# First layer's attention: queries and keys in two float32r halves, score products on two row halves of the array

## The chip, the cores and the metric

The kernel runs on the 8 NeuronCores of one Trainium2 chip, two dies of four cores. The metric is the device time of the slowest core in microseconds. Each core has a matrix engine (TensorE: PE, its weight loads PEld), VectorE (DVE), ScalarE (ACT), GpSimd (POOL) and a queue that issues DMAs (SyncE, SP). The engines run their own programs and meet only at semaphores.

## The reference, cut to what matters

Four layers follow each other; in each, attention and a feed-forward branch read the same normed input, and `x = x + attention * silu(ffn)`. Only the first layer's attention is touched: 1024 tokens a core, 16 heads of 8 numbers each.

```python
qkv = input_sequence @ w_qkv
q, k, v = jnp.split(qkv, 3, axis=-1)
q = q * SCALE
scores = jnp.einsum('bhqd,bhkd->bhqk', q, k)
weights = jax.nn.softmax(scores, axis=-1)
ctx = jnp.einsum('bhqk,bhkd->bhqd', weights, v)
return ctx @ w_out
```

## The kernel before, in words

Every core holds one batch element and computes the whole first layer for it. `layer0` norms the input, and then one block (the projection block) makes queries and keys transposed (128 numbers down, 1024 tokens across) and the values. ACT keeps each of the four query and key chunks twice, in float32 and as bfloat16; DVE (`Split.part_steps`, L199 to L203) takes from the difference a middle and a low bfloat16 part; SP (L212) stores the six parts to DRAM. DVE also turns the feed-forward weights into numbers here (L1530 to L1534). The block ends when the stores have landed and every engine has arrived.

`attention_twice_phase` is the next block. Each score is computed twice. A head has 8 tiles of 128 queries by 1024 keys. First **the scores** (L1231, rows 0 to 71 of a stack: 8 numbers x 3 query parts x 3 key parts): two matmuls of 512 columns a tile into a pair of PSUM banks, of which there are two, and DVE takes the maximum of each query row (L1310). When a head's 8 maxima are there, POOL splits them into three bfloat16 parts (L1190 to L1196), PE turns them (L1240), ACT copies them (L1367), and SP puts them as rows 72 to 74 into the second stack by a DMA (L1170). Then **the turned scores** (L1250, 75 rows, keys down, queries across) come out less their maximum, again two matmuls of 512 columns a tile, each into the one bank of its half; ACT takes the exponential (L1357); and **the weighted sum** (L1264) multiplies by the values. It is a float32 product of four 32-column strips, two instructions a strip, 256 columns each: 8 instructions a tile. Even and odd tiles add into different halves of the output bank. At a head's end ACT keeps 512 columns of it (L1362), PE turns it in four transposes (L1274), DVE adds the halves in four reductions (L1318), inverts the denominator (L1322) and scales (L1326).

The order is written out by hand, the same counter on every engine. PE's step n is: turned scores of tile n-16, left half; scores of tile n, both halves; turned scores of n-16, right half; weighted sum of tile n-18; then what falls due of turning maxima and output. A turned matmul waits for the exponential of the tile before in its bank, a score matmul for the maximum two tiles back, the exponential for its turned matmul. SP loads the stacks of both kinds for each head from DRAM (L1156, 72 rows of 2 KB each), ahead by one head, in the order first stack, second stack, wait for the copied maxima, max rows. Ahead of step 16 `warm_up` (L1467, called at L1279) issues nine float32 matmuls on the identity whose output nobody reads (18 instructions).

Of the kernel before, what the change touches and what calls it, by code (L numbers as in the profile page):

```python
# [5 lines left out]
ALU = mybir.AluOpType  # L6
ACT = mybir.ActivationFunctionType
AX = mybir.AxisListType
F32 = mybir.dt.float32
BF16 = mybir.dt.bfloat16  # L10
U8, U16 = mybir.dt.uint8, mybir.dt.uint16
I32 = mybir.dt.int32

P = 128
# [17 lines left out]
STACK = PART_ROWS * NPART  # L32

# [144 lines left out]
class Split:  # L178
# [35 lines left out]
    def store_count(self):  # L214
        return 16 * NPART * len(self.halves)

# [871 lines left out]
def attention_twice_phase(c, tag, q_dram, k_dram, vh, heads_out):  # L1088
# [3 lines left out]

    nc = c.nc
    PAIRS = HB // 2
    TILES = 2 * UT
    ALL = HB * UT
    NP = 4  # L1100
    ROWS = STACK
    FULL = ROWS + NPART
    FOUR = S // 4
    with ExitStack() as ctx:
        qa, ka, qb, kb = [[c.sb(ctx, f"{tag}_{s}{j}", [FULL, S], BF16) for j in range(2)] for s in ("qa", "ka", "qb", "kb")]
        v = [c.sb(ctx, f"{tag}_v{j}", [P, UT, QUAD], F32) for j in range(2)]
        probsT = [c.sb(ctx, f"{tag}_probsT{j}", [P, S], F32) for j in range(NP)]
        ident = c.sb(ctx, f"{tag}_ident", [P, P], BF16)
        negmax = [c.sb(ctx, f"{tag}_negmax{j}", [P, UT], F32) for j in range(2)]
        none = c.sb(ctx, f"{tag}_none", [P, UT], F32)  # L1110
        max_rest = c.sb(ctx, f"{tag}_max_rest", [P, UT], F32)
        max_parts = c.sb(ctx, f"{tag}_max_parts", [P, NPART * UT], BF16)
        max_rows = c.sb(ctx, f"{tag}_max_rows", [NPART * UT, P], BF16)
        out_parts = [c.sb(ctx, f"{tag}_out_parts{j}", [P, CH], F32) for j in range(2)]
        sums = c.sb(ctx, f"{tag}_sums", [P, UT, DH + 1], F32)
        recip = c.sb(ctx, f"{tag}_recip", [P, UT], F32)
        made_once = c.sem(ctx, f"{tag}_made_once")
# [14 lines left out]
        summed = c.sem(ctx, f"{tag}_summed")  # L1132
# [8 lines left out]
        def real(n, count):  # L1141

            return 0 <= n < count

        def every_pair(engine, pair):
            pair(0)
            pair(1)
            for i in range(2, PAIRS - 1):
                pair(i)
            pair(PAIRS - 1)  # L1150
            pair(PAIRS)

        @block.sync
        def _(sp):
            def load(dst, stack, loaded):
                sp.dma_start(dst[0:ROWS, :], stack).then_inc(loaded, 16)  # L1156

            def first_stacks(head, j):
                at, row = head, head * DH
                after(sp, scores_ready, UT * (head - 1))  # L1160
                load(qa[j], query_stack(q_dram, at), a_loaded[j])
                load(ka[j], key_stack(k_dram, row), a_loaded[j])

            def second_stacks(head, j):
                at, row, kept = head, head * DH, head + 1
                after(sp, turned_ready[1], UT * (head - 1))
                load(qb[j], query_stack(q_dram, at), b_loaded[j])
                load(kb[j], key_stack(k_dram, row), b_loaded[j])
                sp.wait_ge(max_kept, kept)
                sp.dma_start(qb[j][ROWS:FULL, :], max_rows[:, :]).then_inc(rows_loaded, 16)  # L1170

            def pair(i):
                for j in range(2):
                    head = 2 * i + j
                    if real(head + 1, HB):
                        first_stacks(head + 1, 1 - j)
                    if real(head - 1, HB):
                        second_stacks(head - 1, 1 - j)

            first_stacks(0, 0)  # L1180
            sp.wait_ge(made_once, 4)
            every_pair(sp, pair)

        @block.gpsimd
        def _(pool):
            def split_max(head, j):
                done = 4 * head
                pool.wait_ge(maxed, UT * (head + 1))
                after(pool, max_turned, head)
                nc.gpsimd.tensor_tensor(max_parts[:, 0:UT], negmax[j][:, :], none[:, :], ALU.add).then_inc(max_split, 1)  # L1190
                pool.wait_ge(max_split, done + 1)
                nc.gpsimd.tensor_tensor(max_rest[:, :], negmax[j][:, :], max_parts[:, 0:UT], ALU.subtract).then_inc(max_split, 1)
                pool.wait_ge(max_split, done + 2)
                nc.gpsimd.tensor_tensor(max_parts[:, UT:2 * UT], max_rest[:, :], none[:, :], ALU.add).then_inc(max_split, 1)
                pool.wait_ge(max_split, done + 3)
                nc.gpsimd.tensor_tensor(max_parts[:, 2 * UT:3 * UT], max_rest[:, :], max_parts[:, UT:2 * UT], ALU.subtract)\  # L1196
                    .then_inc(max_split, 1)

            def values(head, j):
                after(pool, pv_done, UT * (head - 1))  # L1200
                nc.gpsimd.tensor_copy(v[j][:, :, 0:DH], vh[:, 0, bass.ds(head * UT * DH, UT * DH)]
                                      .rearrange("p (t d) -> p t d", t=UT)).then_inc(v_ready, 1)

            def pair(i):
                for j in range(2):
                    head = 2 * i + j - 1
                    if real(head, HB):
                        split_max(head, 1 - j)
                        values(head, 1 - j)

            for j in range(2):
                nc.gpsimd.memset(kb[j][2 * QUAD:FULL, :], 1.0).then_inc(made_once, 1)
            pool.wait_ge(made_once, 2)
            for j in range(2):
                nc.gpsimd.memset(v[j][:, :, :], 0.0).then_inc(made_once, 1)
            nc.gpsimd.tensor_copy(ident[:, :], c.ident[:, :]).then_inc(made_once, 1)
            nc.gpsimd.memset(none[:, :], 0.0).then_inc(made_once, 1)
            pool.wait_ge(made_once, 6)
            for j in range(2):
                nc.gpsimd.memset(v[j][:, :, DH:DH + 1], 1.0).then_inc(made_once, 1)  # L1220
            every_pair(pool, pair)

        @block.tensor
        def _(pe):
            def scores(i, s):
                n, j, u = TILES * i + s, s // UT, s % UT
                if u == 0:
                    pe.wait_ge(a_loaded[j], 16 * 2 * (i + 1))
                after(pe, maxed, n - 1)
                for h in range(2):  # L1230
                    last = nc.tensor.matmul(score_bank[s % 2][:, h, :], qa[j][0:ROWS, u * P:(u + 1) * P],  # L1231
                                            ka[j][0:ROWS, h * CH:(h + 1) * CH], start=True, stop=True)
                last.then_inc(scores_ready, 1)

            def turn_max(head):
                if head == 0:
                    pe.wait_ge(made_once, 5)
                pe.wait_ge(max_split, 4 * (head + 1))
                after(pe, summed, 4 * (head - 2))
                nc.tensor.matmul(side_bank[0:NPART * UT, 0:P], max_parts[:, :], ident[:, :], start=True, stop=True)\  # L1240
                    .then_inc(max_turned, 1)

            def scores_turned(i, s, h):

                n, j, t = TILES * (i - 1) + s, s // UT, s % UT
                if t == 0 and h == 0:
                    pe.wait_ge(b_loaded[j], 16 * 2 * i)
                    pe.wait_ge(rows_loaded, 16 * (2 * (i - 1) + j + 1))
                after(pe, probs_ready[h], n)
                nc.tensor.matmul(turned_bank[h], kb[j][:, t * P:(t + 1) * P], qb[j][:, h * CH:(h + 1) * CH],  # L1250
                                 start=True, stop=True).then_inc(turned_ready[h], 1)

            def weighted(n, s, head, h):

                j, t = s // UT, s % UT
                if t == 0 and h == 0:
                    pe.wait_ge(v_ready, head + 1)
                    if head < 2:
                        pe.wait_ge(made_once, 8)
                    after(pe, out_kept, head)  # L1260
                pe.wait_ge(probs_ready[h], n + 1)
                cols = slice(t % 2 * FOUR, (t % 2 + 1) * FOUR)
                for x in (2 * h, 2 * h + 1):
                    done = nc.tensor.matmul(out_bank[x * QUAD:(x + 1) * QUAD, cols], v[j][:, t, :],  # L1264
                                            probsT[s % NP][:, x * FOUR:(x + 1) * FOUR], start=(t == 0), stop=(t == UT - 1))
                if h:
                    done.then_inc(pv_done, 1)

            def turn_out(head, j):
                pe.wait_ge(out_kept, head + 1)  # L1270
                after(pe, summed, 4 * head)
# [5 lines left out]
            def pair(i):  # L1277
                if i == 1:
                    warm_up(c, out_bank, 9)  # L1279
# [1307 lines left out]
```

## Time and profile before

| what | us |
|---|---|
| median of three runs (lowest, highest) | 1118.8 (1113.14, 1125.94) |
| profiled execution, span of the slowest core (core 7) | 1119.3 |
| spans of the eight cores | 1096.4 to 1119.3 |
| first layer's attention block, first load issued to last scaling | 33.75 to 265.6 |

The profiled execution has no time of its own beside its span; the span starts with the first instruction and ends with the last, and lies 0.5 us above the median of the runs. In the rows a line number is that of the kernel before; a tile's name stands without its layer's number. A busy PE is modelled to the end of each matmul's latency, so the distance between two starts says more than a duration.

### The profile page before, as it was taken

The numbers are of one execution on the slowest core, as the hardware profiler recorded it, in microseconds if no ns is written. First come the engines' busy times: TensorE is split into PE (matmuls) and PEld (weight loads), VectorE is DVE, ScalarE is ACT, GpSimd is POOL, SyncE is SP. The second block draws the span as 40 slices with busy tenths as digits, with TensorE's granted clock in tenths as the row PEclk, the third lists the DMA queues.
The fourth block names the chain that finished last, engine by engine and source line by source line (L and its number), as shares of the span: only waits on it lengthen the run. The fifth ranks groups of instructions, "written<-read, shape, count | busy, mean of one in ns | idle before, by whom it ended". The sixth has DMA issues, their size and how long they took to land. (4 is left out here: it accounts for less than half of the span.)

```text
span 1119.3 us, 19012 instructions; the slowest of 8 cores (1096.4 to 1119.3 us)
## 1 busy us (share of the span) xinstructions
PE 897.7 (80%) x7106; PEld 500.8 (45%) x7106; DVE 679.0 (61%) x1147; ACT 586.0 (52%) x1139; POOL 158.6 (14%) x340
## 2 busy tenths in 40 slices
PE   3499999998924379889999999998749536888858
PEld 2033333334412125555555555555526424666646
DVE  2677888851006185755667656771244656999954
ACT  2067787775204156755678756775324224444422
POOL 0100100000000200100000100010000006666600
PEclk9599999999976556987899978999769867999979
DMA  2211111102862575755567755731000032111100
GB/s 55 83 49 44 49 54 47 47 22 81 200 173 76 159 233 173 208 173 167 167 202 247 220 167 167 229 117 56 0 1 1 1 95 61 47 46 47 36 1 5
DMA packets 117179, 112.09 MB, mean 100 GB/s; under 512 B 20688, under 2 KB 104704, under 8 KB 117088
## 3 DMA queue, kind: packets, MB, share of 16 engines
q1 hardware_dynamic: 115024, 110.36, 32.9%
q8 instruction: 57, 0.93, 0.4%
q10 hardware_dynamic: 2064, 0.52, 0.2%
q14 instruction: 34, 0.28, 0.1%
HBM read 64.72 MB, written 45.91 MB: 99 GB/s over the span
## 5 line engine op out<-in xcount | busy, mean ns | idle before, releaser
L1310 DVE TENSOR_REDUCE l_att_negmax<-psum 128x1 f32<-128x1024 f32 x128 | 155.8, 1224 | 44.7 <-PE psum L1231 44.6
L1357 ACT ACTIVATE l_att_probsT<-psum 128x512 f32<-128x512 f32 x256 | 148.8, 597 | 45.7 <-PE psum L1250 43.9
L992 DVE TENSOR_REDUCE l_att_negmax<-psum 128x1 f32<-128x1024 f32 x128 | 156.7, 1224 | 4.4
L1036 ACT ACTIVATE l_att_probsT<-psum 128x512 f32<-128x512 f32 x172 | 103.2, 602 | 52.3 <-PE psum L883 47.4
L990 DVE TENSOR_TENSOR psum<-psum,l_att_bias 128x256 f32<-128x256 f32 (+1 forms) x128 | 53.0, 414 | 110.2 <-PE psum L862 83.2
L1250 PE MATMUL psum<-l_att_qb,l_att_kb 75*128 75x512 bf16 x256 | 97.5, 384 | 0.3
L1231 PE MATMUL psum<-l_att_ka,l_att_qa 72*128 72x512 bf16 x256 | 83.2, 409 | 15.5 <-DMA l_att_ka<-l_k_dram 13.3
L1264 PE MATMUL psum<-l_att_probsT,l_att_v 128*32 128x256 f32 x1024 | 81.6, 391 | 0.3 <-issue 0.2
L862 PE MATMUL psum<-l_att_k_last,l_att_q 72*128 72x512 bf16 (+4 forms) x208 | 66.4, 387 | 17.6 <-DMA l_att_k_last<-l_k_last_dram 17.3
L569 ACT ACTIVATE l_att_probs<-psum,l_att_negmax 128x1024 f32<-128x1024 f32 x32 | 35.7, 1115 | 74.8 <-DVE l_att_negmax L517 74.6
L878 PE MATMUL psum<-ident,l_att_windows 128*128 128x128 f32 x352 | 73.3, 301 | 1.0 <-ACT l_att_probsT L1036 0.7
L1048 ACT ACTIVATE l_att_windows<-psum,l_att_negmax 128x256 f32<-128x256 f32 (+1 forms) x128 | 59.3, 463 | 19.2 <-DVE l_att_negmax L992 19.2
L883 PE MATMUL psum<-l_att_q,l_att_k_last 75*64 75x128 bf16 (+4 forms) x240 | 67.4, 303 | 0.0
L883 PE MATMUL psum<-l_att_q,l_att_k_first 75*64 75x128 bf16 (+4 forms) x240 | 65.3, 296 | 0.0
L369 POOL TENSOR_TENSOR l_att_spun<-l_att_unit_rows,l_spin 128x514 f32<-128x514 f32 x32 | 37.5, 1191 | 180.9 <-ACT l_att_unit_rows L575 180.9
L907 PE MATMUL psum<-l_att_probsT,l_att_v 128*32 128x256 f32 (+1 forms) x838 | 60.4, 388 | 0.0
L431 PE MATMUL psum<-w_pos_table,l_att_chosen 128*128 128x256 f32 x192 | 54.2, 391 | 6.2 <-DVE l_att_chosen L497 6.2
L1063 ACT ACTIVATE l_att_bias_rows<-psum 128x512 f32<-128x512 f32 x64 | 38.4, 599 | 39.4 <-PE psum L938 39.3
L878 PEld LDWEIGHTS psum<-ident,l_att_windows 128*128 128x128 f32 x352 | 49.8, 155 | 17.3 <-issue 5.6
L497 DVE SCALAR_TENSOR_TENSOR l_att_chosen<-l_att_rot,w_before,l_att_chosen 128x256 f32<-128x256 f32 x48 | 48.9, 1071 | 12.8 <-ACT l_att_chosen L561 12.8
L1250 PEld LDWEIGHTS psum<-l_att_qb,l_att_kb 75*128 75x128 bf16 x256 | 24.5, 96 | 61.8 <-ACT l_att_probsT L1357 37.9
L862 PE MATMUL psum<-l_att_k_first,l_att_q 72*128 72x512 bf16 (+4 forms) x160 | 44.5, 328 | 9.3 <-ACT l_att_windows L1048 9.2
(377 smaller groups left out, 1585.3 us busy)
## 6 DMA issues: line engine op xcount, KB each, us to landing
l_bias_scratch<-l_att_bias_rows SPq DMA_DIRECT2D x16, 1024.0 KB, 9.7
l_att_bias<-l_bias_scratch SPq DMA_DIRECT2D x16, 1024.0 KB, 8.8
l_band_scratch<-l_att_windows SPq DMA_DIRECT2D x32, 512.0 KB, 5.0
l_att_band<-l_band_scratch SPq DMA_DIRECT2D x16, 1024.0 KB, 6.0
l_bias_scratch<-l_fill SPq DMA_DIRECT2D x2, 1536.0 KB, 8.6
l_band_scratch<-l_fill SPq DMA_DIRECT2D x2, 1536.0 KB, 17.2
l_att_qa<-l_q_dram SPq DMA_DIRECT2D x16, 144.0 KB
l_att_ka<-l_k_dram SPq DMA_DIRECT2D x16, 144.0 KB
```

The lines of the kernel that those rows point to most:

```text
L862: last = nc.tensor.matmul(score_bank[n % 2][:, half, k0 - lo:k1 - lo], q[jq][0:STACK, u * P:(u + 1) * P], k[0:STACK, k0:k1], start=True, s ...
L878: done = nc.tensor.transpose(out[:, u * P - lo:(u + 1) * P - lo], rows[:, x0:x0 + P], c.ident[:, :])
L883: done = nc.tensor.matmul(out[keys, q0 - lo:q1 - lo], k, q[jq][:, q0:q1], start=True, stop=True)
L907: last = nc.tensor.matmul(out_bank[quad * QUAD:(quad + 1) * QUAD, at:at + q1 - q0], v[head % 2][:, m, tile, :], probsT[(n - t + tile) % NP ...
L992: nc.vector.tensor_reduce(negmax[head % 2][:, u:u + 1], flat, AX.X, ALU.max, negate=True).then_inc(maxed, 1)
L1036: nc.scalar.activation(probsT[n % NP][:, half * CH:(half + 1) * CH], turned_bank[half], ACT.Exp).then_inc(probs_ready[half], 1)
L1048: nc.scalar.activation(windows[head % NW][:, u, x0:x0 + w1 - w0], score_bank[n % 2].rearrange("p a n -> p (a n)")[:, w0:w1], ACT.Identity, ...
L1231: last = nc.tensor.matmul(score_bank[s % 2][:, h, :], qa[j][0:ROWS, u * P:(u + 1) * P], ka[j][0:ROWS, h * CH:(h + 1) * CH], start=True, st ...
L1250: nc.tensor.matmul(turned_bank[h], kb[j][:, t * P:(t + 1) * P], qb[j][:, h * CH:(h + 1) * CH], start=True, stop=True).then_inc(turned_read ...
L1264: done = nc.tensor.matmul(out_bank[x * QUAD:(x + 1) * QUAD, cols], v[j][:, t, :], probsT[s % NP][:, x * FOUR:(x + 1) * FOUR], start=(t == ...
L1310: nc.vector.tensor_reduce(negmax[j][:, u:u + 1], score_bank[s % 2].rearrange("p a n -> p (a n)"), AX.X, ALU.max, negate=True).then_inc(max ...
L1357: nc.scalar.activation(probsT[s % NP][:, h * CH:(h + 1) * CH], turned_bank[h], ACT.Exp).then_inc(probs_ready[h], 1)
```

## The change

Queries and keys are kept as two float32r halves (high: what ACT's output in that type holds; low: the rest, by DVE from PSUM). A stack has 32 rows (8 numbers x 2 query halves x 2 key halves) and 2 rows of maxima, 34 in all, 4 KB a row. The first stack lies in rows 0 to 33, the second in rows 64 to 97 of the same tensor, so that the two score products fall on different row halves of the array. PE's step takes them alternately: turned left, scores left, turned right, scores right. The lag between the passes falls from 16 tiles to 13. The weighted sum adds all tiles of a head into the same 256 columns; 256 columns are kept, two transposes turn them, and DVE reads them from PSUM without the reductions. The maxima are split in two halves by two POOL operations. The first head's stack is copied straight out of the halves in SBUF by eight DMAs, at the start of the attention block; the four stores to DRAM are issued behind them, and the loads of the second head behind the stores' landing. The feed-forward weights are made by DVE at the attention's end, in step 128. The POOL fills move into the projection block. The call of `warm_up` in this phase is gone.

```diff
+    def high_step(self, side, g, src, scale):
+        self.nc.scalar.activation(dst, src, ACT.Copy, scale=scale).then_inc(self.high_made, 1)
+    def low_step(self, dve, side, g, src, scale):
+        dve.wait_ge(self.high_made, side * NC + g + 1)
+        self.nc.vector.scalar_tensor_tensor(self.parts[side][1][:, cols], src, scale, self.parts[side][0][:, cols].bitcast(F32),
+                                            ALU.mult, ALU.subtract).then_inc(self.low_made, 1)
...
+        self.q, self.k = [[c.sb(ctx, f"{tag}_{s}{j}", [2 * QUAD + PAIR_ROWS + 2, S], F32R) for j in range(2)] for s in "qk"]
...
+            for j in range(2):
+                nc.gpsimd.memset(self.q[j][rest, :].bitcast(F32), 0.0).then_inc(made, 1)
+                nc.gpsimd.memset(self.k[j][rest, :].bitcast(F32), 0.0).then_inc(made, 1)
...
+    LAG = 13
+    ROWS = PAIR_ROWS
+    FULL = ROWS + 2
+    TURN = 2 * QUAD
...
+            def load(at, q_side, k_side, head, loaded):
+                sp.dma_start(q_side[at:at + ROWS, :].bitcast(F32), query_pairs(q_dram, head)).then_inc(loaded, 16)
+                for y in range(2):
+                    first = at + y * ROWS // 2
+                    sp.dma_start(k_side[first:first + ROWS // 2, :].bitcast(F32), key_pairs(k_dram, head)).then_inc(loaded, 16)
+            first_head()
+            halves.store_steps(sp, (q_dram, k_dram))
+            sp.wait_ge(halves.stored, halves.store_count())
+            for head in range(HB + 1):
+                if head < HB:
+                    if head > 0:
+                        after(sp, scores_ready, UT * (head - 1))
+                        load(0, q[head % 2], k[head % 2], head, a_loaded[head % 2])
+                if head > 0:
+                    done = head - 1
+                    after(sp, turned_ready[1], UT * (done - 1))
+                    load(TURN, q[done % 2], k[done % 2], done, b_loaded[done % 2])
+                    sp.wait_ge(max_kept, done + 1)
+                    sp.dma_start(q[done % 2][TURN + ROWS:TURN + FULL, :].bitcast(F32), max_rows[:, :].bitcast(F32)).then_inc(rows_loaded, 16)
...
-                if i == 1:
-                    warm_up(c, out_bank, 9)
...
-                cols = slice(t % 2 * FOUR, (t % 2 + 1) * FOUR)
...
+            for n in range(ALL + LAG + 5):
                 for h in range(2):
+                    if 0 <= n - LAG < ALL:
+                        scores_turned(n - LAG, h)
+                    if n < ALL:
+                        scores(n, h)
+                if 0 <= n - LAG - 2 < ALL:
+                    weighted(n - LAG - 2)
+                head = head_at(n, 2)
+                if head is not None:
+                    turn_max(head)
+                head = head_at(n, LAG + 3)
+                if head is not None:
+                    turn_out(head)
...
+            for n in range(ALL + LAG + 5):
+                if n < ALL:
+                    top(n)
+                head = head_at(n, LAG + 3)
+                if head is not None:
+                    invert(head)
+                    scale(head)
+                if n == ALL:
+                    late_steps(dve)
```

## Rows read from the trace of the kernel before

**Rows 1.** The page: the span, and the granted clock in 40 slices.
```profile
span 1119.3 us, 19012 instructions; the slowest of 8 cores (1096.4 to 1119.3 us)
...
PEclk9599999999976556987899978999769867999979
```
**Rows 2.** Windows: stretch, length, busy (instructions) per engine, PEclk, DMA share, GB/s.
```profile
30.00:32.00 2.00, 0.00 (x0) 0.00 (x0) 2.00 (x5) 0.00 (x0) 0.00 (x0) 0.64 0.83 311
41.00:58.00 17.00, 14.93 (x31) 2.03 (x29) 16.35 (x14) 1.55 (x2) 0.98 (x5) 0.50 0.13 41
62.00:240.00 178.00, 177.87 (x1389) 59.17 (x1387) 143.30 (x183) 140.75 (x250) 13.45 (x65) 1.00 0.15 46
416.00:440.00 24.00, 23.68 (x128) 13.74 (x130) 12.56 (x16) 13.68 (x28) 1.08 (x5) 0.50 0.60 187
498.00:515.00 17.00, 16.77 (x100) 9.24 (x100) 7.26 (x13) 5.98 (x12) 0.62 (x3) 0.51 0.45 144
515.00:524.00 9.00, 9.00 (x87) 5.39 (x84) 6.83 (x9) 7.70 (x16) 0.00 (x0) 0.99 0.61 194
```
**Rows 3.** Timeline of one steady tile: start, length, engine, line, operation, count, idle before.
```profile
70.52 0.39 PE L1250 MATMUL psum<-l_att_qb,l_att_kb 75*128 75x512 bf16 x1
...
71.18 0.38 PE L1250 MATMUL psum<-l_att_qb,l_att_kb 75*128 75x512 bf16 x1
71.49 0.64 PE L1264 MATMUL psum<-l_att_probsT,l_att_v 128*32 128x256 f32 x8
72.06 0.39 PE L1250 MATMUL psum<-l_att_qb,l_att_kb 75*128 75x512 bf16 x1
```
**Rows 4.** Timeline of SP: the first stack's load of two heads that follow each other.
```profile
111.50 0.80 SPq L1156 DMA_DIRECT2D l_att_qa<-l_q_dram  x1
124.36 0.80 SPq L1156 DMA_DIRECT2D l_att_qa<-l_q_dram  x1
```
**Rows 5.** Timeline of the tail, where only turned scores are left.
```profile
250.67 2.30 ACT L1357 ACTIVATE l_att_probsT<-psum 128x512 f32<-128x512 f32 x4 [0.62 <-PE psum L1250]
260.46 0.66 PE L1274 MATMUL psum<-ident,l_att_out_parts 128*128 128x128 f32 x4
261.44 1.08 ACT L1357 ACTIVATE l_att_probsT<-psum 128x512 f32<-128x512 f32 x2 [0.66 <-PE psum L1250]
```
**Rows 6.** Timeline: end of the projection block, first load, first scores, first exponentials.
```profile
26.53 1.31 ACT L1523 ACTIVATE l_vh<-psum 128x512 f32<-128x512 f32 x2
32.83 0.42 DVE L1534 TENSOR_SCALAR l_w<-w_l_k 128x512 f32<-128x512 uint8 x1
33.75 0.93 SPq L1156 DMA_DIRECT2D l_att_qa<-l_q_dram  x1
41.59 18.90 DVE L1310 TENSOR_REDUCE l_att_negmax<-psum 128x1 f32<-128x1024 f32 x16 [8.34 <-PE psum L1231]
62.52 3.47 ACT L1357 ACTIVATE l_att_probsT<-psum 128x512 f32<-128x512 f32 x6 [6.19 <-PE psum L1250]
```
**Rows 7.** Prices, groups by line and shape: count, busy us, mean ns, idle before.
```profile
L1362 ACT ACTIVATE l_att_out_parts<-psum 128x512 f32<-128x512 f32 x16 | 9.6, 597 | 0.8 <-PE psum L1264 0.7
L2345 ACT ACTIVATE l_lit<-psum 128x256 f32<-128x256 f32 x13 | 5.0, 384 | 10.8 <-PE psum L2328 9.5 <-PE psum L2326 1.3
L1215 POOL MEMSET l_att_v<- 128x256 f32 x2 | 0.6, 316 | 0.1
L1231 PEld LDWEIGHTS psum<-l_att_ka,l_att_qa 72*128 72x128 bf16 x150 | 14.8, 99 | 9.0
L1274 PEld LDWEIGHTS psum<-ident,l_att_out_parts 128*128 128x128 f32 x36 | 3.8, 140 | 3.7 <-issue 3.7
```
**Rows 8.** Timeline: weight loads of float32 matmuls of 512 columns, in the projection.
```profile
21.65 0.34 PEld L1504 LDWEIGHTS psum<-xnT,w_l_qkv 128*128 128x128 f32 x1 [0.52 <-issue]
22.51 0.34 PEld L1504 LDWEIGHTS psum<-xnT,w_l_qkv 128*128 128x128 f32 x1 [0.52 <-issue]
```
**Rows 9.** DMA issues by line: count, KB each, median us to landing.
```profile
l_k_dram<-l_k_parts SPq DMA_DIRECT2D x2, 256.0 KB, 2.3
```

More of the change, by code:

```diff
@@ L1139, in attention_twice_phase, with head_at @@
         block = ctx.enter_context(nc.Block())
[L1141 to L1151, printed above, removed]
+        def head_at(step, after_last):
+            head, left = divmod(step - UT + 1 - after_last, UT)
+            return head if left == 0 and 0 <= head < HB else None
         @block.sync
@@ L1154, in _ @@
         def _(sp):
[L1155 to L1170, printed above, removed]
@@ L1216, in _ @@
[L1216 to L1221, printed above, removed]
+            for head in range(HB):
+                split_max(head)
+                values(head)
         @block.tensor
         def _(pe):
[L1225 to L1229, printed above, removed]
-                for h in range(2):
-                    last = nc.tensor.matmul(score_bank[s % 2][:, h, :], qa[j][0:ROWS, u * P:(u + 1) * P],
-                                            ka[j][0:ROWS, h * CH:(h + 1) * CH], start=True, stop=True)
-                last.then_inc(scores_ready, 1)
@@ L1269, in turn_out, with scores @@
-            def turn_out(head, j):
+            def scores(n, h):
+                head, u = divmod(n, UT)
+                j = head % 2
+                if u == 0 and h == 0:
+                    loads = STACK_LOADS * (head // 2) + (FIRST_LOADS if j == 0 else STACK_LOADS)
+                    pe.wait_ge(a_loaded[j], 16 * loads)
+                if h == 0:
+                    after(pe, maxed, n - 1)
+                done = nc.tensor.matmul(score_bank[n % 2][:, h, :], q[j][0:FULL, u * P:(u + 1) * P],
+                                        k[j][0:FULL, h * CH:(h + 1) * CH], start=True, stop=True)
+                if h == 1:
+                    done.then_inc(scores_ready, 1)
@@ new lines, in weighted @@
+            def weighted(n):
+                head, t = divmod(n, UT)
+                if t == 0:
+                    pe.wait_ge(v_ready, head + 1)
+                    after(pe, out_kept, head)
+                for h in range(2):
+                    pe.wait_ge(probs_ready[h], n + 1)
+                    for x in (2 * h, 2 * h + 1):
+                        done = nc.tensor.matmul(out_bank[x * QUAD:(x + 1) * QUAD, 0:FOUR], v[head % 2][:, t, :],
+                                                probsT[n % NP][:, x * FOUR:(x + 1) * FOUR], start=(t == 0), stop=(t == UT - 1))
+                done.then_inc(pv_done, 1)
@@ L1270, in turn_out @@
+            def turn_out(head):
                 pe.wait_ge(out_kept, head + 1)
[L1271 to L1274 removed]
+                pe.wait_ge(max_kept, min(head + 2, HB))
+                after(pe, head_done, head)
+                for x in range(2):
+                    last = nc.tensor.transpose(side_bank[:, x * P:(x + 1) * P], out_parts[head % 2][:, x * P:(x + 1) * P], c.ident[:, :])
@@ L1533, in _ @@
[L1533 to L1540 removed]
+                for m in range(2 * NC):
+                    side, g = divmod(m, NC)
+                    halves.low_step(dve, side, g, c.psum[:, m, :], scales[side])
```

310 lines of the change are left out of this document (130 added, 180 removed).

## The prediction, as put on record

> **What bounds the kernel now.** I read the page first: PE's granted clock is full in slices 3 to 11 (56 to 308 us) and at 5 tenths in the second [rows 1]. The windows say the same in us: from 62 to 240 PE is busy 177.87 of 178 us at clock 1.00, with DVE at 143 and ACT at 141; from 41 to 58, where only scores run, the clock is 0.50, which is the lower level of 1.2 GHz, though PE is busy 14.93 of 17 [rows 2]. So the first layer's attention has three pieces: a start, a fill at the pace of DVE, and a long PE-bound stretch.
>
> The timeline of one tile gives PE's pace. Turned scores start at 70.52, the second ones at 71.18, the weighted sum at 71.49, the next tile at 72.06: 1.54 us a tile [rows 3]. Three steps of 512 columns take 0.66, so 0.22 each; four of them are 0.88, and 0.66 goes to the weighted sum with the gaps on its two sides. With what falls due once a head, a head takes 124.36 - 111.50 = 12.86 us [rows 4]. In the tail no scores are left, and a head takes 261.44 - 250.67 = 10.77 us [rows 5]: there PE issues turned left, turned right and weighted sum, ACT must finish a half before PE may refill its bank, and the two pass the work back and forth. That tail is the nearest picture of a steady state in which the scores ride along on the other row half.
>
> **The change part by part.** The profiled execution is its span, 1119.3 us [rows 1], 0.5 above the median of 1118.8 shown; what I take off goes off 1119.3, and I read the difference as nothing.
>
> Start. The projection block now ends when ACT has the values, 26.53 + 1.31 = 27.84 [rows 6]; before, DVE's last weight step ended at 33.25 and the first load came 0.5 later, at 33.75 [rows 6]. ACT has four copies fewer, DVE eight passes become four, the stores leave the block. POOL's fills must fit in: six memsets of 1024 columns at four times the 0.32 of 256 columns [rows 7], 7.6 us, with the rest 8.3, where the block has some 8 (its fourth weight load is at 21.65 [rows 8]): just hidden; if they cost half as much again, 4 us show. The attention block starts near 28.4. SP then issues eight DMAs for the first stack. The load of 72 rows takes 0.80 to issue [rows 4]; these have 8 rows each, so between a half of it and the whole, and I take 0.65: 5.2, and 1.7 for the last to land (2.3 for a store, issue included [rows 9]): first scores at 35.3. Before they start 1.07 ahead of DVE's first maximum at 41.59, at 40.52 [rows 6]. Gain 5.2.
>
> Fill. Before: 40.52 to 62.52 is 22.0 us, of which 16 maxima take 18.90, 1.18 each [rows 6]; the rest is the warm-up and the wait behind it. After: 13 steps of 1.18 are 15.3, and 0.5 to the first exponential. At 1.2 GHz two score matmuls take 0.86 and fit under 1.18, so DVE sets the pace whatever the clock. What is late next is the second head's first stack: the four stores are issued from 33.6 and carry 2.1 MB; at 311 GB/s [rows 2] that is 6.7 us, landing near 42; three loads at 0.8 follow and need 2 to 5 us to land: 46.5 to 49.5, wanted at 35.3 + 8 x 1.18 = 44.7. I take 2.5 us of stall (0 to 5), near the low end because no second pair of loads is queued with them as there is before. First exponential at 35.3 + 15.8 + 2.5 = 53.6 against 62.52: 8.9 us in all, 3.7 of them here.
>
> Steady state. The tail's 10.77 a head, changed so: two transposes fewer of four in 0.66 [rows 5], -0.3; ACT keeps 256 columns, 0.38 for 0.60 [rows 7], -0.2; the turned maxima are a float32 product, +0.1. That is 10.4. DVE has 8 x 1.18 = 9.45 and two small operations, at least 9.9: almost as much, so jitter of the one will delay the other. I take 10.5, 1.31 a tile. The trace has no float32r product; its bounds are one pass, the 0.22 of bf16, and the 4 x 0.22 that float32's two instructions of two passes make: the weight loads of float32 matmuls of 512 columns come 0.86 apart at the lower clock [rows 8], which is two passes of 0.43. I take one pass, since a float32r product is one instruction on one part of the number. That two row halves run side by side is not in the trace either; four column strips do, as eight instructions of 256 float32 columns start and end within 0.64 [rows 3]. Bounds: full overlap (pair 0.22) and none (0.44, 12.6 a head). I take full.
>
> The Trainium skill bears here. Loading 128 float32 columns takes PE 140 ns, 128 bf16 columns 99 [rows 7]; a pair of loads is 0.28, longer than the pair's 0.22 of streaming. If loads and not columns pace the pairs, a tile costs 0.13 more, a head 11.5, the stage 17 us more; in the transposes, where such loads stand against 0.05 of streaming, four end within 0.66 [rows 5], so I leave it outside the forecast and inside its range. By the page "TensorE: Matmul & The Clock Gate", section "Weight-path perf modes", weights are loaded fast only where the type is not FP32; the trace agrees as to the direction, 140 against 99.
>
> Clock. The warm-up goes. PE is idle from 27.8 to 35, and the clock had already begun to fall at 30 to 32 (0.64 [rows 2]). So the steady state starts at 1.2 GHz, where a tile costs two pairs at 0.43, the weighted sum at 0.66 + 0.43, with its gaps: 1.95. That mix comes near another stage's: there PE is busy 23.68 of 24 us and 16.77 of 17 at half clock with no warm-up, and then the clock is 1.00 [rows 2]. I take 17 us of it: 8.8 tiles instead of 13, 4.2 x 1.31 = 5.5, rounded to 6 (0 to 9 for none and for 24 us). Once full it should hold: it is full through the tail, with the same work less the scores [rows 1, 5].
>
> Sum of the steady state: from the first exponential, 62.52, to that of the last tile, 261.44, before is 198.9; after is 127/8 x 10.5 + 6 = 172.7. Gain 26.2.
>
> End. A smaller copy, two transposes fewer, no reductions: 1.0. DVE's five weight steps fall in step 128, where it has no maxima left for 13 tiles; 3 us under some 17. SP's loads are three a stack, 256 KB instead of 288; the max rows are due three tiles (3.9 us) after ACT's copy and need 2.3 at the price of a store: nothing, but with the cover down from six us to four. The loads of the next first stack now stand behind them on SP: due six tiles (7.8 us) after that copy, against 2.3, 3 x 0.8 and 2, which is 6.7. The later layers are unchanged.
>
> 1119.3 - 5.2 - 3.7 - 26.2 - 1.0 = 1083.2, so **1083 us**. Its own range: all bounds in its favour (DVE's 9.9 a head, no cold stretch, no stall) -18; loads that pace the pairs, a longer cold stretch and POOL's overrun +26; likelier combinations give 1068 to 1103.
>
> **The rivals.**
> *The clock stays low through the stage* (the other sign). The warm-up is the only dense full-array piece ahead of the steady state; scores alone left the clock at 0.50 for 17 us [rows 2], and the new products use 34 rows where the old used 72. Place: from step 13 to the end. Price: 8 x 1.95 + 0.7 = 16.3 a head, 259 against 173, so 1083 + 86 = 1169. Each us of it costs 1 - 1.31/1.95 = 0.33, so it decides from 127 us on, where 42 us eat the 36 gained and the 6 already counted; a rise between gives values between. Against it: the other stage that came up by itself. The Trainium skill, same page, section "What's actually happening", says that the default state is throttled and that activity releases the throttle; by that rule this rival hangs on how active PE counts.
>
> *The products do not overlap, or take more passes.* Serial at full clock: 12.6 a head, 200, hence 1083 + 27 = 1110; serial at half clock: 2.8 a tile, 23 a head, 367, hence 1277. Four passes, overlapped, full clock: 2 x 0.88 + 0.66 = 2.4 a tile, 19.5 a head, 310, hence 1220. For it: nothing in the trace shows either property. Against: strips do overlap.
>
> *The gain is given away elsewhere*: a stack load late at each head, or the clock of the later layers falling at other places (the cores' spans already lie between 1096.4 and 1119.3 with the same code [rows 1]). 1.7 us a head would take 27: 1100 to 1125.
>
> **How the numbers follow.** Forecast 0.62; clock low throughout 0.14, and a late rise (1103 to 1150) 0.05; serial or more passes 0.13, a quarter of it serial at full clock; given away 0.06. About 1%, 11 us, is what a measurement can tell from no change. Faster by over 1% (under 1107.6): 0.62, and 0.02 each of the late rise and the give-away, 0.66. Within 1%: 0.03 serial, 0.02 late, 0.04 given away, 0.09. Slower: the rest, 0.25. The range leaves out at most 2 in 10: from 1066 to 1169, which takes in the forecast, the give-away and the cold clock up to its price; the forecast's own is 1068 to 1103.
>
> **What would show it.** After: first scores near 35, first exponential near 54; a wait on the first stack ahead of the ninth tile; turned and scores matmuls that start within some tens of ns in pairs, 0.22 from the next; maxima 1.31 apart, heads 10.5; the clock at 0.50 until about 70 and 1.00 then; last exponential near 227. Starts 0.22 apart within a pair mean no overlap; 0.44 or 0.88 mean more passes; 0.50 in the window 100 to 200 means the cold rival. The prediction is wrong if the heads are over 12 us apart at full clock.

## The result and the profile after

The changed kernel takes 1199.38 us (median of 6, 1186.69 to 1203.59) against 1122.47 (median of 6, 1113.14 to 1131.4) for the kernel before: 1.0706 of its time, with a 95% interval of 1.0632 to 1.078. It is 7% slower where 1083 us were predicted. Medians, here and below, take every execution, ratios only those in which neither die lagged behind the other at a lower clock. The profiled run took 1186.69 us. Which row of the page holds the loss is quickly seen: the span, and the granted clock in 40 slices, as [rows 1].

```profile
span 1184.9 us, 18865 instructions; the slowest of 8 cores (1094.4 to 1184.9 us)
...
PEclk9555555555569765579987799999977957999978
```

Slices 2 to 11, up to some 340 us, stand at half clock; before, it was full in slices 3 to 11, from 56 to 308 us. But this is the slowest core. The list of the cores (span, mean granted clock) shows that they no longer agree:

```profile
core 0: 1112.2 us, clock 0.840
core 1: 1184.9 us, clock 0.762
core 2: 1176.6 us, clock 0.768
core 3: 1102.2 us, clock 0.854
core 4: 1178.1 us, clock 0.770
core 5: 1094.4 us, clock 0.850
core 6: 1100.9 us, clock 0.850
core 7: 1109.9 us, clock 0.843
```

Three cores, 1, 2 and 4, lie 64 us or more above the other five and decide the time. They are not fixed cores: in another execution cores 0 and 1 ended at 1096 us and the six others at 1181 us or later. The trace gives the reason. On every core the clock is at 0.50 when the first exponentials come. It then rises at 59.8 us on core 6, at 98.8 on core 3, near 116 on cores 0 and 7, at 135.2 on core 5, and on cores 1, 2 and 4 not before the stage is over. The windows of 100 to 150 us (columns as in [rows 2]), of core 1, then of core 3:

```profile
100.00:150.00 50.00, 50.00 (x278) 16.85 (x274) 28.05 (x29) 25.39 (x50) 1.71 (x9) 0.50 0.09 28
```
```profile
100.00:150.00 50.00, 49.87 (x440) 19.66 (x436) 44.04 (x44) 39.99 (x80) 2.28 (x12) 1.00 0.18 52
```

PE never pauses on core 1: 50.00 of 50 us busy, and yet half clock. It issues 278 matmuls where core 3 issues 440. The last exponentials on core 1, to be compared with those before [rows 5, 261.44]:

```profile
339.02 1.09 ACT L1378 ACTIVATE l_att_probsT<-psum 128x512 f32<-128x512 f32 x2 [1.07 <-PE psum L1300]
```

They come 78 us later there, and the time is 77 us longer; after the last exponential each core needs 829 to 865 us, against 835 to 857 before. So the loss lies wholly in the first layer's attention.

**The pace.** SP loads the rows of maxima (L1250) once a head. Two heads that follow each other, on core 1 (half clock), then on core 3 (full clock):

```profile
151.55 0.70 SPq L1250 DMA_DIRECT2D l_att_q<-l_att_max_rows  x1
...
169.86 0.68 SPq L1250 DMA_DIRECT2D l_att_q<-l_att_max_rows  x1
```
```profile
156.63 0.68 SPq L1250 DMA_DIRECT2D l_att_q<-l_att_max_rows  x1
...
168.11 0.69 SPq L1250 DMA_DIRECT2D l_att_q<-l_att_max_rows  x1
```

That is 18.31 us a head at half clock and 11.48 at full clock; before it was 12.86 [rows 4]. A tile of core 1, turned scores (L1300), scores (L1281) and weighted sum (L1312), with the weight loads of the second pair:

```profile
151.15 0.79 PE L1300 MATMUL psum<-l_att_q,l_att_k 34*128 34x512 f32 x1
...
151.16 0.79 PE L1281 MATMUL psum<-l_att_k,l_att_q 34*128 34x512 f32 x1
...
151.32 0.33 PEld L1300 LDWEIGHTS psum<-l_att_q,l_att_k 34*128 34x128 f32 x1
151.32 0.33 PEld L1281 LDWEIGHTS psum<-l_att_k,l_att_q 34*128 34x128 f32 x1
...
151.75 0.63 PE L1300 MATMUL psum<-l_att_q,l_att_k 34*128 34x512 f32 x1
...
152.30 1.08 PE L1312 MATMUL psum<-l_att_probsT,l_att_v 128*32 128x256 f32 x8
...
153.31 0.79 PE L1300 MATMUL psum<-l_att_q,l_att_k 34*128 34x512 f32 x1
```

The two products of a pair start 0.01 us apart, and their two weight loads start together too: the row halves work side by side. But the second pair starts 0.60 after the first, and the tile takes 2.16; eight of them with the head's transposes (0.62) and the turned maxima (0.41) make 18.31. The same at full clock, core 3:

```profile
150.22 0.18 PEld L1300 LDWEIGHTS psum<-l_att_q,l_att_k 34*128 34x128 f32 x1 [0.41 <-ACT l_att_probsT L1378]
150.22 0.49 PE L1300 MATMUL psum<-l_att_q,l_att_k 34*128 34x512 f32 x1
...
150.55 0.47 PE L1300 MATMUL psum<-l_att_q,l_att_k 34*128 34x512 f32 x1
...
150.96 0.64 PE L1312 MATMUL psum<-l_att_probsT,l_att_v 128*32 128x256 f32 x8
```

Here the pairs are 0.33 apart, not 0.22, and each float32r weight load takes 0.18 us, again side by side with its partner's. At full clock the distance differs from tile to tile, mostly from 0.33 to 0.49 us, because PE also waits for exponentials (0.41 in the first row); at half clock it is 0.60 in every tile.

### The profile page after: what moved, and what is told of

Read it like the earlier page. It is cut to its first block and busy times, and to the rows that moved or that the text cites. A ratio compares the mean times of both kernels' runs of the same rounds, so it can differ in the third digit from the quotient of the medians.

```text
span 1184.9 us, 18865 instructions; the slowest of 8 cores (1094.4 to 1184.9 us)
## 1 busy us (share of the span) xinstructions
PE 979.3 (83%) x7072; PEld 532.6 (45%) x7072; DVE 672.0 (57%) x1081; ACT 573.7 (48%) x1135; POOL 154.4 (13%) x310
## 5 line engine op out<-in xcount | busy, mean ns | idle before, releaser
L1378 ACT ACTIVATE l_att_probsT<-psum 128x512 f32<-128x512 f32 x256 | 139.3, 595 | 127.5 <-PE psum L1300 127.3
L1281 PE MATMUL psum<-l_att_k,l_att_q 34*128 34x512 f32 x256 | 154.5, 706 | 10.3 <-DMA l_att_k<-l_k_low 8.4
L1300 PE MATMUL psum<-l_att_q,l_att_k 34*128 34x512 f32 x256 | 157.0, 711 | 0.0
L1312 PE MATMUL psum<-l_att_probsT,l_att_v 128*32 128x256 f32 x1024 | 137.7, 633 | 0.0
L1086 ACT ACTIVATE l_att_probsT<-psum 128x512 f32<-128x512 f32 x172 | 102.9, 601 | 50.0 <-PE psum L933 44.5
L1300 PEld LDWEIGHTS psum<-l_att_q,l_att_k 34*128 34x128 f32 x256 | 64.1, 309 | 89.0 <-ACT l_att_probsT L1378 64.7
L1281 PEld LDWEIGHTS psum<-l_att_k,l_att_q 34*128 34x128 f32 x256 | 63.9, 307 | 18.4 <-DMA l_att_k<-l_k_low 8.6
L1312 PEld LDWEIGHTS psum<-l_att_probsT,l_att_v 128*32 128x32 f32 x1024 | 25.9, 139 | 82.6 <-issue 82.4
```

The source lines that it names most:

```text
L1086: nc.scalar.activation(probsT[n % NP][:, half * CH:(half + 1) * CH], turned_bank[half], ACT.Exp).then_inc(probs_ready[half], 1)
L1281: done = nc.tensor.matmul(score_bank[n % 2][:, h, :], q[j][0:FULL, u * P:(u + 1) * P], k[j][0:FULL, h * CH:(h + 1) * CH], start=True, stop ...
L1300: nc.tensor.matmul(turned_bank[h], k[j][TURN:TURN + FULL, t * P:(t + 1) * P], q[j][TURN:TURN + FULL, h * CH:(h + 1) * CH], start=True, sto ...
L1312: done = nc.tensor.matmul(out_bank[x * QUAD:(x + 1) * QUAD, 0:FOUR], v[head % 2][:, t, :], probsT[n % NP][:, x * FOUR:(x + 1) * FOUR], sta ...
L1378: nc.scalar.activation(probsT[n % NP][:, h * CH:(h + 1) * CH], turned_bank[h], ACT.Exp).then_inc(probs_ready[h], 1)
```

## The experiments

Two theories stood at the start. **Theory A**: the burst of dense products (`warm_up`) that the change took out is what the clock lacked. **Theory B**: the work of the new steady state itself, half-filled products, is what keeps the clock low, and it does so also behind a burst. The second question was what makes the pairs 0.33 apart. The first four kernels below ran on one chip (8), the next three on another (7), the last on a third (13). The kernel before, timed beside them, took 1121.07, 1115.38 and 1121.56 us there. The kernel after was not timed on chip 7 or 13.

### The burst put back, at the step where it stood

```diff
             for n in range(ALL + LAG + 5):
+                if n == LAG:
+                    warm_up(c, out_bank, 9)
                 for h in range(2):
```

> The changed kernel with the nine float32 matmuls of warm_up put back ahead of step 13, where the turned scores begin. Theory (the clock is all of the loss): on every core the clock rises to its upper level at about 56 to 62 us and stays, every head takes 11.5 us as on the cores that did rise in the changed kernel, the last exponential comes near 53 + 3 + 15.9 x 11.5 = 238 us against 262 of before, and the slowest core needs about 1095 us (1087 to 1105), a ratio of 0.975 to before. Rival (34-row products cannot hold the clock once it is up): it falls back within the stage, heads of 18.3 us return, 1150 us or more.

Measured: 1198.97 us (1190.72 to 1208.5), ratio 1.0702 [1.0574, 1.0829]. The theory missed, with no gain at all; the rival came true. Core 6 in time, and its windows from the end of the burst on:

```profile
50.67 4.21 PE L1490 MATMUL psum<-ident 128*128 128x128 f32 x18
...
56.29 0.50 PE L1300 MATMUL psum<-l_att_q,l_att_k 34*128 34x512 f32 x1 [0.42 <-ACT l_att_probsT L1380]
...
57.47 0.49 PE L1300 MATMUL psum<-l_att_q,l_att_k 34*128 34x512 f32 x1 [0.20 <-ACT l_att_probsT L1380]
...
58.39 0.64 PE L1312 MATMUL psum<-l_att_probsT,l_att_v 128*32 128x256 f32 x8
```
```profile
54.00:57.00 3.00, 2.58 (x13) 1.46 (x11) 1.06 (x1) 1.26 (x3) 0.00 (x0) 0.74 0.00 0
57.00:65.00 8.00, 7.80 (x48) 2.89 (x50) 5.05 (x6) 4.86 (x10) 0.57 (x3) 0.62 0.01 3
```

The burst did raise the clock, on 7 of 8 cores, for 3.4 us; on core 6 it fell again at 59.0. Later it rose at 65.8 us there, at 119.4 to 210.0 on five others, and not within the stage on cores 2 and 3. What stood behind the burst were two steps without a weighted sum, in which PE waited 0.42 and 0.20 us for exponentials. In the kernel before, turned scores of 75 rows and scores of 72 followed it, and the clock was full from 62 us on [rows 2]. So with 34 rows the burst at this step is not enough; this neither confirmed nor excluded B.

### The kernel before, without its burst

```diff
-                if i == 1:
-                    warm_up(c, out_bank, 9)
```

> The kernel before with its warm_up in the first layer's attention taken out, nothing else. Theory (the removal alone is enough to lose the clock): the clock stays at its lower level on most cores for most of the stage, a tile takes 4 x 0.43 + 1.1 = 2.8 us, a head 22 to 23, the last exponential comes near 400 us, the kernel takes 1200 to 1260. Rival (it takes the removal and the products of 34 rows together): with 72 and 75 rows PE counts as busier, the clock comes up by itself on every core within some 25 us, at a cost of about 8 us: 1125 to 1135.

Measured: 1229.94 us (1158.65 to 1275.18), against 1121.07 beside it; no ratio is given, as the six executions lie too far apart. The traced one is the shortest of the six. Its heads took 23.69 us at half clock until the clock rose, at 101.7 us on core 1 and as late as 195.4 on core 4, and 12.86 at full clock behind it. On cores 2, 3 and 5 it rose to 0.81 near 124 us, and to full near 186. The time came out as expected, but the last exponential of the traced execution came at 277 to 320 us and not near 400. Core 4:

```profile
62.00:100.00 38.00, 38.00 (x166) 9.47 (x170) 15.98 (x14) 16.69 (x30) 1.03 (x5) 0.50 0.07 22
100.00:150.00 50.00, 50.00 (x214) 12.66 (x210) 22.23 (x34) 21.90 (x38) 2.86 (x14) 0.50 0.09 28
150.00:200.00 50.00, 50.00 (x235) 13.16 (x234) 23.74 (x32) 23.80 (x42) 2.31 (x11) 0.55 0.09 30
```

Here too PE is busy without a pause for over 130 us at half clock. So the old kernel owed its early rise to those 18 products, and this was to be seen ahead of the change with one run. It also shows that products of 72 and 75 rows, one after the other, do not bring the clock up soon either.

### Both products on the same row half

The second stacks get tensors of their own in rows 0 to 33; the burst stays at step 13.

```diff
+        self.q2, self.k2 = [[c.sb(..., [PAIR_ROWS + 2, S], F32R) ...
...
-                nc.tensor.matmul(turned_bank[h], k[j][TURN:TURN + FULL, t * P:(t + 1) * P],
-                                 q[j][TURN:TURN + FULL, h * CH:(h + 1) * CH], ...
+                nc.tensor.matmul(turned_bank[h], k2[j][0:FULL, t * P:(t + 1) * P],
+                                 q2[j][0:FULL, h * CH:(h + 1) * CH], ...
```

> As the kernel with the warm-up back, but the second stacks lie in tensors of their own at rows 0 to 33, so both score products use the same row half of the array. Theory (row halves overlap, and the pairs are paced by something beside the streaming): the four products of a tile then start at least 0.22 us apart each, a tile costs 0.2 to 0.5 us more than the 1.31 of a steady tile, a head 13 to 15 us instead of 11.5, 25 to 55 us more than with two row halves. Rival (the halves do not overlap): the same time as with two row halves, within 5 us.

Measured: 1303.25 us (1295.1 to 1305.37), ratio 1.1619 [1.154, 1.1698]. Apart from a rise of 3.4 us on five cores the clock stays at 0.50 through the stage on all eight. A tile of core 3:

```profile
150.63 0.79 PE L1302 MATMUL psum<-l_att_qt,l_att_kt 34*128 34x512 f32 x1
151.22 0.62 PE L1283 MATMUL psum<-l_att_k,l_att_q 34*128 34x512 f32 x1
151.65 0.62 PE L1302 MATMUL psum<-l_att_qt,l_att_kt 34*128 34x512 f32 x1
152.08 0.62 PE L1283 MATMUL psum<-l_att_k,l_att_q 34*128 34x512 f32 x1
152.63 1.08 PE L1314 MATMUL psum<-l_att_probsT,l_att_v 128*32 128x256 f32 x8
```

The four products now follow each other, 0.43 apart once they run, and a head takes 25.13 us instead of 18.31. The expected sizes, 13 to 15 us a head and 25 to 55 us in all, were for full clock, which no core had; the kernel took 104 us more than the one with two row halves, near the 109 that 16 heads of 6.8 us more make. Both facts settle a rival of the prediction: a float32r product of 512 columns is one pass (0.43 at half clock), and the row halves overlap, which is worth 6.8 us a head at half clock.

### bfloat16 halves

The run with the burst at step 13 again, with queries, keys and maxima in two bfloat16 halves. The scores are then made from shorter parts of the numbers than with float32r halves or with the three bfloat16 parts of before.

```diff
-        self.parts = [[c.sb(ctx, f"{tag}_{s}_{half}", [P, N], F32R) ...
+        self.parts = [[c.sb(ctx, f"{tag}_{s}_{half}", [P, N], BF16) ...
...
-        self.q, self.k = [[c.sb(..., [2 * QUAD + PAIR_ROWS + 2, S], F32R) ...
+        self.q, self.k = [[c.sb(..., [2 * QUAD + PAIR_ROWS + 2, S], BF16) ...
```

> As the kernel with the warm-up back, but the two halves, the stacks and the maxima are bfloat16 instead of float32r (the numbers are coarser; the row counts, columns and order are the same, the bytes of a stack half). Theory (loading float32r weights, 0.18 us each, is what makes a pair start 0.33 after the other): pairs then start 0.22 to 0.25 us apart, a head takes 10.4 to 10.8 us instead of 11.5, 10 to 17 us less than with float32r. Rival (switching between row halves and column strips, or the exponential's turn, is the cost): heads of 11.3 us or more, under 4 us of difference.

Measured: 1155.62 us (1140.89 to 1161.72), ratio 1.0316 [1.0197, 1.0436]; heads of 16.55 us at half and 10.46 at full clock. The groups of core 6 from 150 to 220 us, the maxima and a weight load, and below them the weight load of float32r on core 3 of the kernel after, from 120 to 220 us:

```profile
L1351 DVE TENSOR_REDUCE l_att_negmax<-psum 128x1 f32<-128x1024 f32 x54 | 65.0, 1224 | 3.5 <-PE psum L1284 1.9
...
L1284 PEld LDWEIGHTS psum<-l_att_k,l_att_q 34*128 34x128 bf16 x108 | 9.5, 93 | 0.0
```
```profile
L1281 PEld LDWEIGHTS psum<-l_att_k,l_att_q 34*128 34x128 f32 x140 | 24.4, 183 | 0.0
```

At half clock, the same core, two pairs:

```profile
80.77 0.60 PE L1303 MATMUL psum<-l_att_q,l_att_k 34*128 34x512 bf16 x1
...
81.17 0.63 PE L1303 MATMUL psum<-l_att_q,l_att_k 34*128 34x512 bf16 x1
```

With bfloat16 the loads take 93 ns instead of 183, and the pairs are 0.40 apart at half clock instead of 0.60. The head falls by 1.0 us at full clock and by 1.8 at half clock, and DVE, idle 3.5 us beside 65.0 busy, becomes the bound. So float32r sets the wider pace of the pairs, and not the change of row half. That its weight loads do it is the likely reading: the streaming of 512 float32r columns took no more than 0.43 in the run before. It is not shown apart, as the edit also changes the operand that streams. The kernel gained 43 us on the one with float32r and the same burst, more than the 10 to 17 expected for full clock. The clock did what it had done before: a rise of 3.4 us, then late rises at 124 to 272 us, and none in the stage on core 5. So the number format is not what keeps it down.

### The burst where the weighted sum begins

```diff
             for n in range(ALL + LAG + 5):
+                if n == LAG + 2:
+                    warm_up(c, out_bank, 9)
```

> The kernel after the change, with the burst of 18 products of 128 rows placed at the step where the weighted sum begins (n == LAG + 2), instead of two steps earlier. Theory (a full load behind the burst keeps what the burst raised): with the burst two steps earlier the clock fell back after 3.4 us, while TensorE still waited for exponentials; here every step behind it has scores, turned scores and the weighted sum. The granted clock rises at 57 to 60 us on at least 7 cores and stays; heads take 11.5 us; the last exponential stands at 238 to 243 us instead of 340; run 1093 to 1105 us. Rival (the stage's own load cannot hold the clock that soon): a rise of some 3 us and back, heads of 18.3 us until a late rise at a time of each core's own, run 1185 to 1205 us.

Measured: 1103.12 us (1094.82 to 1114.77), ratio 0.9858 [0.9783, 0.9933]. The same 18 products two steps later: the clock rises at 55.4 to 60.4 us on all 8 cores and holds at least until 226 us, heads take 11.50, and the spans lie between 1074.5 and 1093.0. Core 2:

```profile
55.73 2.21 PE L1490 MATMUL psum<-ident 128*128 128x128 f32 x11
...
58.53 0.64 PE L1312 MATMUL psum<-l_att_probsT,l_att_v 128*32 128x256 f32 x8
```

As expected. Theory A was right with an addition: the full load has to follow the burst directly. 34-row products hold a full clock as long as scores, turned scores and weighted sum all run; by themselves they bring it up late or not at all in most cases. In the tail, where the scores have ended, it fell again ahead of the last exponential on six cores, at 226.1 to 237.9 us.

### The same burst with bfloat16 halves

The edit is that of the two runs before together.

> As the run before, with queries, keys and maxima in two bfloat16 halves instead of two float32r halves (rounded inputs of the scores). Theory: clock up at 57 to 60 us and kept, heads of 10.5 us as measured with these halves at full clock, last exponential at 222 to 228 us, run 1078 to 1092 us, faster than both kernels. Rival (the clock falls back): heads of 16.5 us until a late rise, run 1140 to 1165 us.

Measured: 1082.8 us (1073.26 to 1093.23), ratio 0.9672 [0.96, 0.9745]; heads of 10.46 us, last exponential near 219 us on six cores, somewhat earlier than expected. Cores 2 and 3 were granted 0.81 for most of the stage, with heads of 11.28 us and last exponentials at 232 and 235.

### No burst, 64 rows instead of 34

The test of B by itself: the kernel after the change, with both products widened to a full row half. The added 30 rows are zeros on both sides, so the scores are the same, and the number of columns, of instructions and of loaded stacks too.

```diff
-        self.q, self.k = [[c.sb(..., [2 * QUAD + PAIR_ROWS + 2, S], F32R) ...
+        self.q, self.k = [[c.sb(..., [P, S], F32R) ...
...
-                ... matmul(score_bank[n % 2][:, h, :], q[j][0:FULL, ...], k[j][0:FULL, ...]
+                ... matmul(score_bank[n % 2][:, h, :], q[j][0:TURN, ...], k[j][0:TURN, ...]
...
-                ... matmul(turned_bank[h], k[j][TURN:TURN + FULL, ...], q[j][TURN:TURN + FULL, ...]
+                ... matmul(turned_bank[h], k[j][TURN:P, ...], q[j][TURN:P, ...]
```

> The kernel after the change, without any burst, with both score products of 64 rows of the array instead of 34 (the 30 rows added are zeros; columns, instructions and loads of memory unchanged). It asks whether it is the few rows at work that leave the clock low although TensorE is busy all the time. Theory (rows at work count): the clock rises by itself on all 8 cores, before 110 us, and stays; heads 11.5 us behind it; run 1095 to 1140 us. Rival (rows do not count, only the time busy): times of rise as in the kernel after the change, 60 to 135 us on five cores and never on three, run 1185 to 1205 us. A cost of the rows themselves would show as heads longer than 18.3 us at half clock or 11.5 us at full clock.

Measured: 1092.34 us (1084.99 to 1099.27), ratio 0.9764 [0.9697, 0.9832], a little below the expected 1095 to 1140. The clock rises on all 8 cores between 58.4 and 62.3 us and stays. Core 1 in windows, then two pairs of it:

```profile
50.00:58.00 8.00, 7.81 (x26) 3.62 (x26) 7.46 (x7) 5.06 (x8) 0.00 (x0) 0.50 0.23 67
58.00:62.00 4.00, 4.00 (x34) 1.60 (x30) 2.77 (x3) 2.29 (x5) 0.57 (x3) 0.75 0.03 6
62.00:100.00 38.00, 37.95 (x336) 14.86 (x334) 33.47 (x34) 30.29 (x61) 1.71 (x9) 1.00 0.16 50
```
```profile
150.49 0.50 PE L1300 MATMUL psum<-l_att_q,l_att_k 64*128 64x512 f32 x1
...
150.82 0.39 PE L1300 MATMUL psum<-l_att_q,l_att_k 64*128 64x512 f32 x1
```

The first row, with 7.81 of 8 us busy, is like that of the kernel after on the same core (8.00 of 8, clock 0.50); the rows behind part. The added rows cost the products nothing: pairs 0.33 apart, heads 11.48 us. Ahead of the stage POOL has four fills more, and the first maxima come some 1.5 us later, at 36.3 to 38.4 us. Within the stage nothing but the rows at work differs in the program, and three cores at half clock through the whole stage become none.

One thing beside the edit differs: the kernel after was not timed on this chip. A comparison inside one chip comes from the tail, where turned scores and weighted sum are left in both this run and the one with the burst at step 15, long after that burst. Core 7 there (34 rows), then core 7 here (64 rows):

```profile
226.00:242.00 16.00, 16.00 (x77) 5.28 (x80) 0.43 (x2) 8.26 (x16) 0.00 (x0) 0.50 0.01 2
```
```profile
226.00:238.00 12.00, 11.99 (x98) 4.84 (x97) 0.43 (x2) 9.00 (x18) 0.00 (x0) 1.00 0.01 2
```

PE is busy throughout in both; with 34 rows the clock fell ahead of the last exponential on six cores, with 64 rows on none. Together with the next run, on a third chip, this shows B's part: it is the few rows that left the clock low beside a PE that was always busy.

### bfloat16 halves and 64 rows, no burst

> The two steps that each helped, together: bfloat16 halves instead of float32r halves (rounded inputs of the scores), score products of 64 rows with 30 of them zeros, and no burst anywhere. Theory (rows at work bring the clock up as soon as the weighted sum begins, and bfloat16 weights load faster): clock up at 57 to 61 us on all 8 cores and kept, heads of 10.5 us, last exponential at 216 to 222 us, run 1072 to 1084 us, as fast as the burst at the weighted sum with the same halves (1082.8) or some us below. Rival (bfloat16 products, shorter on the array, leave the clock low even with 64 rows, so that the burst is still needed): the clock rises later than 100 us on some cores, heads of 16.6 us until then, run 1110 to 1165 us.

Measured: **1070.14 us** (1066.31 to 1082.54), ratio 0.9585 [0.9475, 0.9695], the fastest of all, below both kernels. The clock rises at 55.7 to 59.9 us on all cores, heads take 10.46, the last exponentials come at 218 to 221 us, and the cores' spans are 1052.3 to 1064.5; the time is 2 us below the expected range. The granted clock on the page:

```profile
PEclk9599999999665559999799999697889669999969
```

Against before, the last exponential comes 41 us earlier and the time is 51 us shorter. The other 10 us lie behind the stage: from the last exponential to its end a core takes 834 to 845 us, against 835 to 857 before. What made them there was not followed up.

## Why the prediction was wrong

**Start and fill: right.** The first maximum comes at 34.4 to 37.1 us on the eight cores; 35.3 for the first scores with 1.07 behind makes 36.4. The second head's stack was late as said; core 3:

```profile
46.56 2.07 PE L1281 MATMUL psum<-l_att_k,l_att_q 34*128 34x512 f32 x4 [1.34 <-DMA l_att_k<-l_k_dram]
```

The stall is 1.34 us where 2.5 were taken, and first exponentials stand at 50.4 to 53.0 against 53.6.

**Overlap and passes: right.** Partners start 0.01 us apart, and serial products of 512 columns are 0.43 apart at half clock.

**The pace: mis-sized.** The term "I take 10.5" measured 11.48. It is the case that the prediction named, costed at 11.5 and left "outside the forecast": loads, not columns, pace the pairs. That 11.5 was met to 0.02 us is in part luck: it came from two loads of 140 ns one after the other, and the trace has loads of 183 ns side by side, and waits for exponentials beside them. The argument for leaving the case out came from the transposes [rows 5]. But four of them in 0.66 are 0.165 each, three times the 0.05 of streaming and near the 0.14 of a load, so that row spoke for the loads and not against them. The cold tile, taken as 1.95 with 0.43 a pair, measured 2.16, for the same reason, and the head 18.31 instead of 16.3.

**The clock: the step that failed.** It reads: "That mix comes near another stage's [...] I take 17 us of it". The 17 us of half clock were some 290 on the three cores that decide. The other stage was judged by PE's busy time [rows 2]. But it runs on 72 and 75 rows and, in its transposes, on the whole array, and the new products on 34. The run with 64 rows shows what such filling is worth: half clock for 6 to 8 us from the first exponential. The number of rows of one product is not the whole of it, since 72 and 75 rows without the burst stayed at half clock until 101.7 to 195.4 us; two products of 64 rows side by side have 128 at work. No run separates the two. That the number of rows had halved stood in the rival's paragraph and was given 0.14. The next sentence failed too, "Once full it should hold: it is full through the tail": on four of the five cores of the kernel after whose clock had risen, it fell in the tail, at 233.8 to 264.9 us, ahead of the last exponential.

The sum confirms it. The rival's 1169, the upper end of the stated range, took a cold head at 16.3; plus 16 heads of 2.0 us more it is 1201, and 1199.38 were measured. The forecast with heads of 11.5 us, 1083 + 17 = 1100, less some 4 us for a clock that is up by 60 instead of 70 us, is 1096; the run with 64 rows took 1092.34 beside 1115.38 for before, and [rows 1] was 1119.3.

The Trainium skill, page "TensorE: Matmul & The Clock Gate", section "What's actually happening", says that the gate is set by how busy PE has been. If that is read as busy time, the trace disagrees: 50.00 of 50.00 us busy on core 1 at 0.50. The measurement decides here: rows at work count, even rows of zeros. The Trainium skill, page "TensorEngine Tiling (Array Packing)", section "Key Properties", says that different tiles can load weights and multiply in parallel; the trace agrees, with products and loads of a pair starting within 0.01 us of each other.

**What stays open.** Why the rise came at 59.8 us on one core, at 98.8 to 135.2 on four and never in the stage on three, with the same instructions, was not settled. The runs show only that it differs between cores, between executions, and between kernels with this load. Neither was the kernel after run on the chip of the two runs that cured it, nor was a product of 64 rows run without a partner. How much of the burst's success at step 15 is due to the weighted sum behind it and how much to the missing waits was not separated.

## What to carry to other kernels

TensorE can stay at half clock although it is never idle, if its products fill little of the array. So before taking out a warm-up burst or thinning the products, take out the burst alone, and compare the granted clock core by core with that of a stretch whose products fill as much of the array. Filling unused rows with zeros costs the products no time (11.48 us a head with 34 and with 64 rows) and here brought the clock up on every core. A burst of dense products held here only where the full work followed at once. Where two row halves run side by side, do not price a pair by its columns alone: with float32r pairs were 0.60 apart at half clock, with bfloat16 0.40.

## What the runs showed of the hardware

- TensorE busy 100% of the time stayed at half clock for some 290 us with products of 34 rows, and the kernel before for over 130 us without its burst. With 64 rows, two products side by side, the clock was full 6 to 8 us after the first exponential with float32r.
- Float32r weights of 128 columns take 183 ns to load at full clock, with 34 rows as with 64; bfloat16 take 93. Loads and products on different row halves start together; two products of 512 columns on one row half start 0.43 apart at half clock.
- The granted clock also had a level of 0.81, on cores 2 and 3 in the run with the burst at step 15 and bfloat16, where a head of 10.46 us took 11.28, and on cores 2, 3 and 5 in the kernel before without its burst, where a head of 12.86 took 15.20.
